# Spike counts that start from x1 divided by the gate, and one product for the output

**Profile.** The page is one execution under the profiler, slowest core; times in us unless marked ns, Lnnn a source line. Parts: engine busy times, 40 slices in busy tenths (PEclk is TensorE's granted clock), DMA queues, the critical chain, the costliest instruction groups (busy, mean ns, idle before and its releaser), DMA issues.

```text
span 59.6 us, 1126 instructions; the slowest of 8 cores (57.3 to 59.6 us)
## 1 busy us (share of the span) xinstructions
PE 49.7 (83%) x355; PEld 45.6 (77%) x355; DVE 42.9 (72%) x143; ACT 30.1 (51%) x70; POOL 25.3 (42%) x48
## 2 busy tenths in 40 slices
PE   4999479659999999999999999999999999960000
PEld 3668379359999879889799898999999999940000
DVE  0026608997414896998899978566999999999940
ACT  2600741937558747846955786009879287000000
POOL 5506231754500720000299454802901248889900
PEclk9999999999999999999999999999999999999995
DMA  0579793000000000000000000000000000022022
GB/s 0 136 155 122 224 315 142 7 0 0 0 0 0 0 11 0 11 0 0 0 0 0 0 0 0 11 0 0 0 0 0 0 0 17 0 88 84 4 88 88
DMA packets 3222, 2.24 MB, mean 38 GB/s; under 512 B 400, under 2 KB 2832, under 8 KB 3216
## 3 DMA queue, kind: packets, MB, share of 16 engines
q1 hardware_dynamic: 3072, 2.03, 13.0%
q10 hardware_dynamic: 144, 0.13, 0.9%
HBM read 1.64 MB, written 0.52 MB: 36 GB/s over the span
## 4 chain that ended last, share of the span: by engine, by line
PE 46%; DVE 30%; DMA 10%; SPq 4%; issue 3%; ACT 3%
PE work L465 14%; DMA x_in<-x 10%; DVE spikes L871 8%; PE work L442 7%; DVE act L878 7%; PE work L452 4%; PE scores L306 4%; PE scores L308 4%; PE scores L307 4%; DVE spikes L867 3%; DVE more_spikes L871 3%; DVE more_spikes L867 2%; SPq L274 1%; DVE gated L893 1%; PE work L393 1%
## 5 line engine op out<-in xcount | busy, mean ns | idle before, releaser
L465 PE MATMUL work<-values,probs_t 128*128 128x128 f32 x72 | 9.0, 277 | 0.1
L465 PEld LDWEIGHTS work<-values,probs_t 128*128 128x128 f32 x72 | 8.4, 192 | 0.3 <-issue 0.3
L497 PE MATMUL work<-wproj_sb,act 128*128 128x128 f32 x64 | 7.8, 275 | 0.0
L1003 POOL TENSOR_TENSOR rstd<-var,minus_half 128x2 f32<-128x2 f32 x4 | 3.2, 808 | 10.1 <-DVE var L795 10.1
L497 PEld LDWEIGHTS work<-wproj_sb,act 128*128 128x128 f32 x64 | 7.5, 191 | 0.0
L639 ACT ACTIVATE probs<-scores,neg_max 128x128 f32<-128x128 f32 (+7 forms) x8 | 5.9, 742 | 2.9 <-DVE neg_max L814 2.9
L788 DVE BATCH_NORM_STATS2 stats<-x_in 128x6 f32<-128x128 f32 x8 | 1.9, 283 | 6.8 <-DMA x_in<-x 6.8
L814 DVE TENSOR_REDUCE neg_max<-scores 128x1 f32<-128x128 f32 (+7 forms) x8 | 5.9, 748 | 0.8 <-PE scores L436 0.8
L1015 POOL TENSOR_TENSOR h_l<-h,h_h 128x256 fp32r<-128x256 f32 x4 | 2.9, 730 | 5.9 <-ACT h L661 5.9
L353 PE MATMUL scores<-const-bfloat16-1.0 128*128 128x256 bf16 x21 | 4.6, 415 | 0.8 <-PEq L1096 0.8
L667 ACT ACTIVATE relu<-work 128x512 f32<-128x512 f32 x8 | 4.7, 597 | 1.1 <-PE work L308 0.8
(11 more groups left out here) (115 smaller groups left out, 130.2 us busy)
## 6 DMA issues: line engine op xcount, KB each, us to landing
x_in<-x SPq DMA_DIRECT2D x4, 128.0 KB, 5.0
wmod_sb<-w_mod SPq DMA_DIRECT2D x1, 256.0 KB, 5.1
wfc_sb<-w_fc_t SPq DMA_DIRECT2D x1, 256.0 KB, 5.7
wproj_sb<-w_proj_t SPq DMA_DIRECT2D x1, 256.0 KB, 5.9
out<-y_out SPq DMA_DIRECT2D x4, 64.0 KB, 1.6
out<-y_out SPq DMA_DIRECT2D x2, 128.0 KB, 1.8
wqk_sb<-w_qk ACTq DMA_DIRECT2D x1, 128.0 KB, 3.2
wmod_sb<-w_mod SPq DMA_DIRECT2D x1, 128.0 KB, 3.5
```

The lines of the kernel that those rows point to most:

```text
L465: last = mm(dst[:, 0:D], probs_t[t][:, kt, :], values[:, kt, :], start=kt == 0, stop=kt == t)
L497: last = mm(dst[:, i * P:(i + 1) * P], act2[c][:, j, own], wproj_sb[:, j, :], start=j == 0, stop=j == NF - 1)
```

**Old kernel.**

- time, median of 3 runs (lowest to highest): 62.42 us (62.34 to 63.34)
- span of the profiled execution, slowest core (core 7): 59.6 us
- spans of the eight cores: 57.3 to 59.6 us
- mean granted TensorE clock, die 0 / die 1: 0.920 / 0.928
- busy PE / DVE / ACT / POOL: 49.7 / 42.9 / 30.1 / 25.3 us
- chain that ended last: PE 46%, DVE 30%, DMA 10%, SP's queue 4%

**Computes.**

```python
h = layernorm(x) * (1 + ca) + sa
x = x + ga * attention(h)                 # x is called x1 in the kernel from here on
h = layernorm(x) * (1 + cb) + sb
y = square(relu(h @ W_fc.T)) @ W_proj.T   # the "current"
mem = 0
for _ in range(5):
    reset = mem > 1
    mem = 0.9 * mem + y - reset
    spk += mem > 1
x = x + gb * spk / 5
# gates: gb = (2 * (gb >= 0) - 1) * max(abs(gb), 0.25), one row of 128 for each core
```

**Modification.** The gate is at least 0.25 in size, so it can be divided by: x1 + gate * count = gate * (x1 / gate + count). DVE forms the reciprocal of the gate row once (invert_gate, a 128x128 instruction between maximum(4) and copy_probs(2, 0)). POOL multiplies x1 by it, tile by tile (begin_count, eight instructions of 128x128: tiles 1 and 5 ahead of the last h2_low_part, the other six behind it). Each part is counted by five scalar_tensor_tensor instructions in one chain that starts from this product. The output of a part is then one product with the gate row; the sum of two counts and the addition of x1 are gone, as are the buffers more_spikes, spikes_all and gated. POOL forms the output of part 1 ahead of that of part 4.

```diff
--- before.py
+++ after.py
@@ -75,8 +75,6 @@
     PARTS = [[0, 1], [1, 1], [2, 2], [4, 1], [5, 1], [6, 2]]
     DIRECT = [2, 3, 4, 5]
     NO = len(PARTS)
-
-    TWO_COUNTS = [0, 1, 2, 5]
 
     POOL_SPLIT = [0, 1, 2, 3]
     ACT_NORM = [0]
@@ -202,9 +200,9 @@
         relu = [sb(f"relu{c}", [P, NF, width(c)]) for c in range(NC)]
         act2 = [sb(f"act2{c}", [P, NF, width(c)]) for c in range(NC)]
         current = sb("current", [P, NT, D])
-        spikes, more_spikes = sb("spikes", [P, NT, D]), sb("more_spikes", [P, NT, D])
-        spikes_all = sb("spikes_all", [P, NT, D])
-        gated = sb("gated", [P, NT, D])
+        gb_inverse = sb("gb_inverse", [P, D])
+
+        spikes = sb("spikes", [P, NT, D])
         y_out = sb("y_out", [P, NT, D])
 
 
@@ -236,16 +234,13 @@
         shift1_step = sems("shift1_step")
 
         x1_step = sems("x1_step", NT)
+        count_begun = sems("count_begun", NT)
 
         stats2_step, rstd2_ready, z2_ready = sems("stats2_step"), sems("rstd2_ready"), sems("z2_ready")
         h2_high, h2_whole, h2_low = sems("h2_high"), sems("h2_whole"), sems("h2_low")
         relu_ready, act2_ready = sems("relu_ready"), sems("act2_ready")
 
         current_ready, output_step = sems("current_ready", NO), sems("output_step", NO)
-
-        def counted(o):
-
-            return NUM_STEPS + (o in TWO_COUNTS)
 
         block = ctx.enter_context(nc.Block())
 
@@ -275,7 +270,7 @@
 
             def store(o):
 
-                sp.wait_ge(output_step[o], counted(o) + 2)
+                sp.wait_ge(output_step[o], NUM_STEPS + 1)
                 sp.dma_start(out_v[:, part_rows(o), :], y_out[:, part_rows(o), :]).then_inc(stored, 16)
 
             load_x(0)
@@ -860,16 +855,13 @@
                     dve.wait_ge(current_ready[o], 1)
                     src = current[:, own, :]
 
-                counts = [spikes, more_spikes] if o in TWO_COUNTS else [spikes]
+                for t in part_tiles(o):
+                    dve.wait_ge(count_begun[t], 1)
                 for n in range(NUM_STEPS):
-                    count = counts[n % len(counts)]
-                    if n < len(counts):
-                        v.tensor_scalar(count[:, own, :], src, thetas[n], None, ALU.is_gt).then_inc(output_step[o], 1)
-                    else:
-
-                        dve.wait_ge(output_step[o], n + 1 - len(counts))
-                        v.scalar_tensor_tensor(count[:, own, :], src, thetas[n], count[:, own, :],
-                                               ALU.is_gt, ALU.add).then_inc(output_step[o], 1)
+                    if n:
+                        dve.wait_ge(output_step[o], n)
+                    v.scalar_tensor_tensor(spikes[:, own, :], src, thetas[n], spikes[:, own, :],
+                                           ALU.is_gt, ALU.add).then_inc(output_step[o], 1)
 
             def square(c, u):
                 n = FC_BLOCKS[c]
@@ -878,21 +870,16 @@
                 v.tensor_tensor(act2[c][:, own, :], relu[c][:, own, :], relu[c][:, own, :], ALU.mult)\
                     .then_inc(act2_ready[c], 1)
 
-            def second_residual(o):
+            def invert_gate():
+                dve.wait_ge(rows_step, 1)
+                v.reciprocal(gb_inverse[:, :], bias_gb_rows[:, 1, :]).then_inc(rows_step, 1)
+
+            def gate_output(o):
 
                 dve.wait_ge(output_step[o], NUM_STEPS)
-                dve.wait_ge(rows_step, 1)
                 own = part_rows(o)
                 gate = bias_gb_rows[:, 1, :].unsqueeze(1).to_broadcast([P, PARTS[o][1], D])
-                total = spikes
-                if o in TWO_COUNTS:
-                    total = spikes_all
-                    v.tensor_tensor(total[:, own, :], spikes[:, own, :], more_spikes[:, own, :], ALU.add)\
-                        .then_inc(output_step[o], 1)
-                    dve.wait_ge(output_step[o], counted(o))
-                v.tensor_tensor(gated[:, own, :], total[:, own, :], gate, ALU.mult).then_inc(output_step[o], 1)
-                dve.wait_ge(output_step[o], counted(o) + 1)
-                v.tensor_tensor(y_out[:, own, :], gated[:, own, :], x1[:, own, :], ALU.add).then_inc(output_step[o], 1)
+                v.tensor_tensor(y_out[:, own, :], spikes[:, own, :], gate, ALU.mult).then_inc(output_step[o], 1)
 
             statistics1(0)
             silu_rest()
@@ -918,6 +905,7 @@
             maximum(2)
             maximum(3)
             maximum(4)
+            invert_gate()
             copy_probs(2, 0)
             first_residual(0)
             invert_sum(2)
@@ -961,7 +949,7 @@
             count_spikes(3)
             count_spikes(2)
             count_spikes(5)
-            second_residual(5)
+            gate_output(5)
 
         @block.gpsimd
         def _(pool):
@@ -1025,21 +1013,17 @@
                 row = bias_gb_rows[:, 0, :].unsqueeze(1).to_broadcast([P, len(tiles(c)), D])
                 g_.tensor_tensor(x_res[:, rows(c), :], x_in[:, rows(c), :], row, ALU.add).then_inc(x_res_ready[c], 1)
 
-            def second_residual(o):
+            def begin_count(t):
+                pool.wait_ge(x1_step[t], 2)
+                pool.wait_ge(rows_step, 2)
+                g_.tensor_tensor(spikes[:, t, :], x1[:, t, :], gb_inverse[:, :], ALU.mult).then_inc(count_begun[t], 1)
+
+            def gate_output(o):
 
                 pool.wait_ge(output_step[o], NUM_STEPS)
-                pool.wait_ge(rows_step, 1)
                 own = part_rows(o)
                 gate = bias_gb_rows[:, 1, :].unsqueeze(1).to_broadcast([P, PARTS[o][1], D])
-                total = spikes
-                if o in TWO_COUNTS:
-                    total = spikes_all
-                    g_.tensor_tensor(total[:, own, :], spikes[:, own, :], more_spikes[:, own, :], ALU.add)\
-                        .then_inc(output_step[o], 1)
-                    pool.wait_ge(output_step[o], counted(o))
-                g_.tensor_tensor(gated[:, own, :], total[:, own, :], gate, ALU.mult).then_inc(output_step[o], 1)
-                pool.wait_ge(output_step[o], counted(o) + 1)
-                g_.tensor_tensor(y_out[:, own, :], gated[:, own, :], x1[:, own, :], ALU.add).then_inc(output_step[o], 1)
+                g_.tensor_tensor(y_out[:, own, :], spikes[:, own, :], gate, ALU.mult).then_inc(output_step[o], 1)
 
             constants()
             deviation1(0)
@@ -1062,12 +1046,20 @@
             h2_low_part(2)
             h2_low_part(1)
             deviation2(3)
+            begin_count(1)
+            begin_count(5)
             h2_low_part(3)
-            second_residual(4)
-            second_residual(1)
-            second_residual(0)
-            second_residual(3)
-            second_residual(2)
+            begin_count(0)
+            begin_count(4)
+            begin_count(2)
+            begin_count(3)
+            begin_count(6)
+            begin_count(7)
+            gate_output(1)
+            gate_output(4)
+            gate_output(0)
+            gate_output(3)
+            gate_output(2)
 
 
 def kernel(**inputs):
```

**After the run.** Change in run time: +2.6%.

| | before | changed |
|---|---|---|
| time, median (lowest to highest) | 62.38 us (62.25 to 63.34, 4 runs) | 63.59 us (63.31 to 64.91, 4 runs) |
| ratio, 95% interval | 1 | 1.0264 (1.0214 to 1.0314) |
| span of the profiled execution, slowest core | 59.6 us (core 7) | 61.4 us (core 3) |

The changed kernel is slower. The ratio is formed from the executions in the chip's faster state alone, the medians from all of them. The medians differ by 1.21 us (1.9%) and the ratio stands for 1.3 to 2.0 us; why it comes out above the medians cannot be told from the times in the table. On another chip, beside one of the experiments, the same kernel took 62.70 us, ratio 1.017 (1.009 to 1.025).

What follows compares the result with a forecast made beforehand. DVE, without a pause from 41.6 us on, was taken to bound the kernel. The terms -1.3 + 1.0 + 0.9 + 0.3 + 0.5 gave +1.4 us, of which 1.3 was kept: 63.7 us, 8 times in 10 between 62.4 and 64.7.

Steps and rivals of the forecast that it cites:

- The bound: From 41.6 us on, DVE works without a pause and its last output ends the kernel.
- The end: Last output on DVE: the sum of two counts and one of two instructions behind it go, saving 1.3 us.
- The dependent comparisons of 128x256: Parts 2 and 5 on DVE: dependent comparisons start 0.44 us apart, alternating ones 0.33; together 1.0 us more.
- POOL's products over part 1: Six POOL products follow h_l while DVE counts from SBUF; the last three comparisons each wait for POOL, 0.9 us more.
- The chains of the two small parts that read SBUF, 1 and 0: Counts of parts 0 and 1 on DVE: slower chains cost 0.3 us more.
- The reciprocal: 128x128 on DVE where it is nearly full: own time between 0.29 and 1.23 us, 0.5 us reaching the end.
- comparisons which read the current from PSUM would be untouched: DVE's comparisons that read PSUM should not be slowed by POOL's moved products.

**Why the prediction was right.**

The forecast was 63.7 us, slower by 1.3 us, within 62.4 to 64.7; measured were 63.59 us and a ratio of 1.026, interval 1.021 to 1.031. The mechanism held, and most of its sum, but one term was left out and two were off in size. That the time came out within 0.1 us of the forecast is in part luck: the timeline of VectorE grew by 1.5 to 1.6 us, which is 0.2 to 0.3 more than forecast, while the medians of the times differ by only 1.21 us.

The main cause of the slowdown: the change takes instructions away from the end of VectorE (DVE), which sets the end of this kernel, but makes those before them dependent on each other and puts GpSimd's (POOL's) new instructions over them. What it saves, 1.3 us, is used up by the dependence, and what POOL's products and the reciprocal cost comes on top. With every second comparison of the four parts that had two counts before sent to another buffer again (never added, so that neighbours are independent and the number of instructions stays), the changed kernel took 61.56 us against 62.70 beside it, and the count of spikes with the last output was 1.52 us shorter on DVE, which brings the whole back to the kernel before within 0.1 us. Without POOL's products (the output then lacks x1) DVE needs 0.85 us less. That makes the dependence the largest single cost.

Point by point, by the timeline of DVE:

- The bound. The forecast said that DVE works without a pause to the end from the squares on, and that its last output ends the kernel. It held: from one fixed point of the attention to the last output on DVE the changed kernel takes 35.92 us against 34.34, +1.58 by adding the medians of three stretches, +1.50 by the medians of the whole, and this is the whole difference.
- The end (forecast -1.3). The sum of the two counts, the product and the addition took 1.74 us on the profiled core, the single product takes 0.42: -1.32. Right in size, but 0.41 of it is no instruction saved: the product before took 0.83 us because POOL's last output lay over it, and three undisturbed instructions take about 1.3. The forecast took the 1.74 us as a whole and didn't see this. On half of the cores POOL lay over the sum instead, which took 0.99.
- The dependent comparisons of 128x256 (forecast +1.0). They started 0.33 us apart with two alternating counts and start 0.45 apart with one: the two parts of this shape, parts 2 and 5, take 2.16 and 2.28 us against 1.65 and 1.77, together +1.02. Right, and shown in both directions: the kernel before with one count everywhere gets the same 2.16 and 2.28, the changed kernel with alternating buffers the same 1.65 and 1.78. On this the Trainium skill, "VectorE: DVE Perf Modes", section "The DRAIN you can't avoid", says otherwise: there a semaphore after each DVE instruction costs nothing extra, because the next one waits for the pipeline to empty anyway. By that rule the two chains would have cost nothing. In this case every comparison waits for a semaphore in both kernels. One that waits for the comparison two before it starts 0.33 us behind its neighbour, whose own duration is 0.41; one that waits for its neighbour starts about 0.12 us later than that, and the measurement decides.
- POOL's products over part 1, the first part counted, which reads its current from SBUF (forecast +0.9). It takes 2.33 us against 1.42, +0.91. Right in size, and POOL sets it: with the products left out it takes 1.86. The dependence has no share of its own here, since with its neighbours independent the part still takes 2.33. But neither are the two costs to be added: without the products the chain still leaves 0.44 of the 0.91. The slower of two paces counts.
- The chains of the two small parts that read SBUF, 1 and 0 (forecast +0.3). This step missed: part 1 hid its share in the collision, and part 0 takes 1.77 us against 1.67. The term is +0.1. With its neighbours independent again it takes 1.28, so its chain does cost 0.49. Before, POOL's outputs of earlier parts lay over part 0 and slowed it; now they are fewer, and this gives back 0.39.
- The reciprocal (forecast 0.5, less 0.1 for slack of TensorE). This term was too small. The instruction holds DVE for 0.86 us, and with it alone added to the kernel before, the stretch from there to the squares grew by 0.62 us, from 18.60 to 19.22, exactly as in the changed kernel. The other 0.24 us was slack of TensorE (PE): before, PE took up its next products 0.30 us after DVE's instruction for x had ended (24.43 and 24.73), with no idle time of its own; now it waits 0.40 us for it and starts 0.06 us after its end (25.59 and 25.65). So the forecast was right that PE has slack, and what it had too small was the time of the instruction.
- What was left out. Of POOL's eight products only six were followed. The other two stand ahead of h_l (POOL's last low part of the layer's input) and lie over the last two z instructions of DVE (the second normalisation), which took 0.60 us and take 0.89, with 0.30 more from the squares to the first comparison. Without the products this stretch is 3.82 us again, from 4.11.

The sum of these terms is -1.32 + 1.02 + 0.91 + 0.10 + 0.62 + 0.30 = +1.63, against +1.50 or +1.58 by the medians of eight cores. The terms but for the reciprocal are those of the profiled cores, and half of the cores of the kernel before took 0.2 us more at the end. The forecast's steps sum to +1.4, reduced to +1.3; the small parts overcounted by 0.2 stood against 0.2 too little for the reciprocal and 0.3 for the z pair.

That comparisons which read the current from PSUM would be untouched held: the five of part 4, which follows part 1, take 1.50 us with three products of POOL beside them, and without. For the comparisons with all operands in SBUF, the Trainium skill, "SBUF — State Buffer", section "SBUF: two separate sides", gives the reason: DVE and GpSimd share a pair of ports that is locked for a whole instruction, and DVE needs it when it has two SBUF inputs or runs in a 2-port mode. By that rule the trace agrees: the comparison that started with POOL's h_l took 0.82 us in the kernel before, not 0.28, and ended at 46.75, just behind h_l's own end at 46.60, and in the changed kernel the ones behind keep time with POOL's products, 0.46 us apart. The z instructions, which read one tensor, from SBUF, were slowed too (0.60 to 0.89). The kernel that moved the products to other moments shows the same: part 1 lost 0.30 us, and the squares, whose operands lie in SBUF, grew by 0.28.

**What to carry to other kernels.**

Go by the distance from start to start, not by durations: an instruction that continues the result of its neighbour starts later than an independent one (here 0.45 us apart, not 0.33, at 128x256), so dropping a second accumulator can cost more than the sum it saves (done alone in the kernel before, it made DVE's last stretch 1.19 us longer). Before giving POOL new work, lay every one of its instructions over DVE's timeline, and look for those of DVE whose operands all lie in SBUF; moving them only helps if they land where DVE reads PSUM, and the whole order behind them shifts too. A constant formed once is not free on an engine without idle time: a place to look for is a wait of that engine (DVE waited 0.74 us for rstd ahead of the third z pair here; that place was not tried).

**What the hardware showed that was not expected.**

- Two causes of delay on one stretch overlap rather than add. Part 1 took 1.42 us with two counts and h_l of POOL alone, 1.87 with one count, 2.33 with POOL's products and one count, and 2.33 with POOL's products and two buffers.
- The reciprocal of 128x128 took 0.86 us of DVE's time up to the next start, where a copy of the same shape stands at 0.29 us and a maximum over eight times the elements at 1.23.
- From a fixed point in the attention on, the eight cores repeat DVE's stretches within a few hundredths of a microsecond, while they reach that point up to 2.8 us apart (20.44 to 23.19 us, in the changed kernel without POOL's products). Stages of the trace told costs of 0.3 us that the times could not.
